# A causal cross-attention layer in one hand-ordered program: another front and side order, transposed scores two steps ahead in the last iteration, last rows scaled by VectorE in two passes

## Chip, cores and metric

One core of one Trainium2 chip. The metric is device time in microseconds (us) of one launch, the median of several runs.

## What is computed

```python
def _L0_xattn_ref(queries, keys, values, Wq, bq, Wk, bk, Wv, bv, gamma, beta):
    B, S, D = queries.shape          # 8, 512, 256; 16 heads of dh = 16
    Q = relu(queries @ Wq.T + bq)    # K, V: the same of keys, values (= ctx)
    scores = einsum('bhqd,bhkd->bhqk', Qh, Kh) / sqrt(dh)
    key_mask = sign(abs(keys.sum(-1)))
    scores = where(key_mask[:, None, None, :] == 0.0, NEG, scores)
    scores = where(tril(ones((S, S))) == 0.0, NEG, scores)
    attn = softmax(scores, axis=-1) * sign(abs(queries.sum(-1)))[:, None, :, None]
    out = einsum('bhqk,bhkd->bhqd', attn, Vh)    # then heads side by side
    out = out + queries
    mean, std = out.mean(-1), std(out, axis=-1, ddof=1)
    return gamma * (out - mean) / (std + EPS) + beta
```

The inputs and the result are float32.

## The kernel before

Each batch of 512 rows is one unit of work. Its scores are computed twice. The plain **scores** (`scores`, L933, banks `ps_s`) serve only for the row maxima, which VectorE takes by `step_max` (L725). The **transposed scores** (`scores_t`, L957, bank `ps_t`) have the maxima already subtracted, as two further rows of the stacked operands, and go through ScalarE's exponential (L565) into `probs`; the **products** with the values (`products`, L988, bank `ps_o`) follow. Both operands are kept as stacks of high and low parts (`stack_K`, `stack_Q`), filled by DMAs that the SyncE queue issues (L307), with rows for the causal blocks (`fixed`), the key mask, and the maxima (L343). A causal matmul of two small tables (L965) closes each score bank.

A batch has 20 steps (`STEPS`), five for each of four groups of heads. The program is written as a loop over iterations t = 0 to 8 and steps m = 0 to 19, once for each engine, and each engine goes through its own instructions in that order. In iteration t TensorE does the plain scores of batch t, and 16 steps behind (`LAG`) the transposed scores and products: from m = 16 those of batch t, before that those of batch t - 1. So iteration 0 has plain scores alone up to step 15, and iteration 8 transposed scores and products alone. In iteration 8 the transposed scores take `ps_t` and the two `ps_s` banks in turn.

At fixed steps stands one **side job** each, named by `SIDE`: V, K and Q are the projections of the next batch (K and Q of iteration t > 0 or batch > 0 are three-term products of high and low parts, L895), O the transposition of a group's output (L912), M that of the maxima (L907), KM that of the key mask (L900), VS the sum of the values (L904). All share the bank `ps_side`; a side job waits until the one before has been read (`held`): O by VectorE (`output_group`), the rest by ScalarE (`evacuate`).

ScalarE evacuates, takes the high parts, and does the exponentials; GpSimd (the tables' POOL) takes low parts (L439 of the projections, L447 of the inputs), prepares the values (`value_sum`: bias, clamp, sums; `values`: times the key mask, into `v_op`), adds the residual to the outputs (`addend`, `residual`), and multiplies and shifts the normalised rows before it issues their DMA (`leave`, L503 to L508). In iteration t its order is: Q low part of batch t, residual(t-2, 3), input low parts of batch t+1, addend(t-1) and residuals, low parts, value sum, values, and at the end leave(t-2). VectorE takes maxima, scales outputs, and does the statistics of batch t-2 in small pieces (`normalise`, at the steps of `NORM`).

The front, before iteration 0: constants are made on GpSimd; `fix_rows` copies the fixed rows into the stacks (VectorE and ScalarE for batch 0, ScalarE within iteration 0 for batch 1, steps of `FIX_STEPS`). TensorE projects the first half of K and Q, the values, then the key mask of batch 0 from VectorE's `no_key`, then the second half.

The end: after the last output group VectorE runs `normalise` of batch 7, ScalarE scales four tiles of rows (L627), VectorE multiplies each by gamma and adds beta (L856, L857), and SyncE issues four DMAs.

## Time and profile before

| | |
|---|---|
| median of 3 runs | 420.64 us (420.29 to 420.75) |
| profiled execution | 424.02 us, its span 422.1 us |
| mean granted TensorE clock | 0.939 |
| TensorE busy | 367.4 us (87%) |
| VectorE busy | 315.4 us (75%) |
| ScalarE busy | 290.5 us (69%) |
| GpSimd busy | 287.1 us (68%) |
| chain that ended last, shares | TensorE 34%, GpSimd 24%, VectorE 19%, ScalarE 11%, issue 8% |

The span is from the first instruction to the last; the 1.9 us to the execution's own time lie around it. Busy shares are means over stages that differ: iterations 0, 7 and 8 lack parts of the others' work. A busy TensorE is one that has matmuls under way, at the granted clock of the moment (1.00 is 2.4 GHz, 0.50 is 1.2). The rows of a timeline give start, duration, engine, line and tile; in square brackets stands how long the engine had been idle, and what released it.

### The profile page before, as it was taken

What the parts mean: (1) busy time and instruction counts of PE and PEld (TensorE: products, weight loads), DVE (VectorE), ACT (ScalarE), POOL (GpSimd) and SP (SyncE); (2) the same over time, 40 slices, a digit from 0 to 9 for tenths busy, and PEclk for the clock granted to TensorE, in tenths of its full rate; (3) what the DMA queues carried; (4) which work ended last, traced back from release to release, by engine and by line L of the source; (5) the groups of instructions that cost most, each with busy time, mean ns of one, the idle gap of its engine ahead of it and who ended that gap; (6) DMA issues with size and microseconds to landing.
All of it is one profiled execution on the core that took longest, in us unless ns stands there. A gap on an engine that the chain in (4) does not pass through costs nothing.

```text
span 422.1 us, 10177 instructions
## 1 busy us (share of the span) xinstructions
PE 367.4 (87%) x3860; PEld 221.3 (52%) x3860; DVE 315.4 (75%) x636; ACT 290.5 (69%) x374; POOL 287.1 (68%) x431
## 2 busy tenths in 40 slices
PE   8668599999999999899989998999989987887850
PEld 7345366656565655556555565566555544443420
DVE  4545477676789886988698877877698859887836
ACT  5278948777777776778767875777777864577641
POOL 6785358666857598839984898659983995105860
PEclk9955689999999999999999998999999997999995
DMA  5685045233522345133514253233513232000111
GB/s 187 139 220 156 0 155 179 79 100 130 177 79 86 121 137 171 51 114 115 181 54 128 82 179 126 72 134 128 180 50 104 68 126 68 2 2 5 51 50 51
DMA packets 28768, 44.70 MB, mean 106 GB/s; under 512 B 4496, under 2 KB 11280, under 8 KB 28720
## 3 DMA queue, kind: packets, MB, share of 16 engines
q1 hardware_dynamic: 26096, 39.07, 28.7%
q0 software_dynamic: 1328, 3.81, 3.2%
q10 hardware_dynamic: 1296, 1.18, 1.0%
q8 instruction: 30, 0.49, 0.5%
q14 instruction: 18, 0.15, 0.1%
HBM read 13.76 MB, written 4.19 MB: 43 GB/s over the span
## 4 chain that ended last, share of the span: by engine, by line
PE 34%; POOL 24%; DVE 19%; ACT 11%; issue 8%; SPq 2%; DMA 1%; POOLq 0%; DVEq 0%; ACTq 0%
DVE block_max L725 9%; PE ps_o L988 8%; PE ps_s L933 6%; PE ps_side L895 5%; PE ps_t L957 4%; POOL v_raw L458 4%; ACT probs L565 4%; POOL y L506 3%; POOL y L503 3%; POOL v_raw L455 3%; PE ps_side L878 3%; POOL v_op L472 3%; ACT stack_Q L639 2%; PE ps_s L965 2%; PE ps_side L912 2%
## 5 line engine op out<-in xcount | busy, mean ns | idle before, releaser
L725 DVE TENSOR_REDUCE block_max<-ps_s 128x8 f32<-128x1024 f32 x160 | 194.4, 1219 | 49.1 <-PE ps_s L965 47.7
L565 ACT ACTIVATE probs<-ps_t 128x1024 f32<-128x1024 f32 x150 | 153.4, 1023 | 75.0 <-PE ps_t L965 73.7
L988 PE MATMUL ps_o<-probs,v_op 128*32 128x512 f32 (+3 forms) x1024 | 89.7, 445 | 5.5 <-ACT probs L565 5.5
L933 PE MATMUL ps_s<-stack_K,stack_Q 53*128 53x384 f32 (+3 forms) x512 | 85.3, 393 | 8.3 <-DMA stack_Q<-parts_q 5.4
L933 PEld LDWEIGHTS ps_s<-stack_K,stack_Q 53*128 53x128 f32 x512 | 43.9, 199 | 67.4 <-issue 53.7
L957 PE MATMUL ps_t<-stack_Q,stack_K 55*128 55x384 f32 (+2 forms) x480 | 66.3, 334 | 7.0 <-ACT probs L565 6.9
L496 POOL TENSOR_TENSOR acc<-acc,base 128x256 f32<-128x256 f32 x31 | 22.7, 731 | 42.1 <-DVE acc L768 41.0
L957 PEld LDWEIGHTS ps_t<-stack_Q,stack_K 55*128 55x128 f32 x480 | 41.1, 189 | 14.9 <-ACT probs L565 13.3
L965 PE MATMUL ps_s<-triangle,select 64*128 64x128 bf16 (+1 forms) x680 | 47.4, 219 | 0.0
L439 POOL TENSOR_TENSOR parts_q<-proj_q,parts_q 128x256 fp32r<-128x256 f32 x30 | 21.2, 729 | 26.4 <-ACT parts_q L594 26.3
L965 PE MATMUL ps_t<-triangle,select 64*128 64x128 bf16 (+1 forms) x600 | 38.6, 207 | 0.0
L988 PEld LDWEIGHTS ps_o<-probs,v_op 128*32 128x32 f32 x1024 | 23.5, 108 | 26.7 <-issue 16.6
L878 PE MATMUL ps_side<-wv_sb,ctxT_sb 128*128 128x257 f32 x112 | 35.4, 443 | 1.2 <-ACT v_sum L620 0.9
L965 PEld LDWEIGHTS ps_s<-triangle,select 64*128 64x128 bf16 x680 | 20.8, 100 | 18.6 <-issue 13.0
L458 POOL TENSOR_SCALAR v_raw<-v_raw 128x256 f32<-128x256 f32 x32 | 28.0, 900 | 3.3 <-DVE no_key L718 2.7
L447 POOL TENSOR_TENSOR in_low_K<-ctxT_sb,in_high_K 128x256 fp32r<-128x256 f32 x28 | 19.5, 724 | 8.7 <-ACT in_high_K L586 8.7
L439 POOL TENSOR_TENSOR parts_k<-proj_k,parts_k 128x256 fp32r<-128x256 f32 x28 | 20.0, 735 | 6.5 <-ACT parts_k L594 6.5
L447 POOL TENSOR_TENSOR in_low_Q<-xT_sb,in_high_Q 128x256 fp32r<-128x256 f32 x28 | 19.7, 735 | 6.6 <-ACT in_high_Q L586 6.5
L878 PEld LDWEIGHTS ps_side<-wv_sb,ctxT_sb 128*128 128x128 f32 x112 | 21.0, 208 | 6.1 <-ACT v_sum L620 1.1
L490 POOL TENSOR_TENSOR base<-base,x_sb 128x256 f32<-128x256 f32 x32 | 22.5, 732 | 0.6
L572 ACT ACTIVATE oT<-ps_o,least_denom 128x512 f32<-128x512 f32 x32 | 21.8, 682 | 1.4 <-PE ps_o L988 1.4
L792 DVE BATCH_NORM_STATS2 stats<-acc 128x6 f32<-128x256 f32 x32 | 11.8, 415 | 14.6 <-POOL acc L496 14.5
(135 smaller groups left out, 613.5 us busy)
## 6 DMA issues: line engine op xcount, KB each, us to landing
stack_K<-parts_k SPq DMA_DIRECT2D x96, 128.0 KB, 2.8
stack_Q<-parts_q SPq DMA_DIRECT2D x92, 128.0 KB, 2.7
ctxT_sb<-in_ctxT SPq DMA_DIRECT2D x8, 512.0 KB, 3.5
xT_sb<-in_xT SPq DMA_DIRECT2D x8, 512.0 KB, 4.2
x_sb<-in_x SPq DMA_DIRECT2D x8, 512.0 KB, 3.5
out<-y POOLq DMA_DIRECT2D x7, 512.0 KB, 4.9
stack_Q<-parts_q ACTq DMA_DIRECT2D x4, 128.0 KB, 5.1
stack_K<-no_key_row SPq DMA_DIRECT2D x32, 8.0 KB
```

Of the source, the lines that this page charges most:

```text
L439: g.tensor_tensor(parts[o][:, 1, c], proj[o][:, c], parts[o][:, 0, c].bitcast(F32), ALU.subtract)\
L447: g.tensor_tensor(low_of[o][:, c, h], in_sb[o][:, c, h], high_of[o][:, c, h].bitcast(F32), ALU.subtract)\
L458: steps.add(g.tensor_scalar(v_raw[:, q, 0:D], v_raw[:, q, 0:D], 0.0, None, ALU.max))
L490: g.tensor_tensor(base[:, q, :], base[:, q, :], x_sb[b % 2][:, q, :], ALU.add).then_inc(base_ready, 1)
L496: g.tensor_tensor(acc[b % 2][:, :, cols], acc[b % 2][:, :, cols], base[:, :, cols], ALU.add)\
L565: nc.scalar.activation(probs[:, slot:slot + 2, :], t_banks(b, j)[:], ACT.Exp, scale=SCALE).then_inc(p_ready, 1)
L725: v.tensor_reduce(dst, ps_s[n % 2][:].rearrange("p b (c k) -> p b c k", k=P), AX.X, ALU.max)\
L878: last = mm(bank[:, 0:D + 1], ctxT_sb[:, c, i * P:(i + 1) * P], wv_sb[:, c, :], start=(c == 0), stop=(c == KC - 1))
L933: mm(banks[:, s, c:c + w], q_s[rows, pair, tile * P:(tile + 1) * P], k_s[rows, pair, 0:w], start=(k == 0), stop=False, skip_group_check=True)
L957: mm(banks[:, s, c:c + w], k_s[rows, pair, tile * P:(tile + 1) * P], q_s[rows, pair, S - w:S], start=(k == 0), stop=False, skip_group_chec ...
L965: last = mm(diagonals(banks[:, s, :], columns, e), select[rows, e, :], triangle[rows, side, :].unsqueeze(1).to_broadcast([SUB, len(columns ...
L988: last = mm(ps_o[r * VC:(r + 1) * VC, S - w:S], v_op[b % 2][:, tile, 4 * group + r, :], probs[:, slot, c:c + w], start=(tile == 0), stop=( ...
```

## The change

In the front: the key mask of batch 0 comes from two matmuls of ones with the context (`KEY_SUMS`), turned into the mask row by VectorE's `first_mask`, and GpSimd issues its DMAs. The rows of `fix_rows` for batch 1, and those of batch 0's second Q half, are copied by GpSimd (`pool_rows`); one of the first two Q copies goes to VectorE. `least_denom` is made later. The multiplication of the values by the key mask goes (`key_mask` is no longer there): GpSimd clamps straight into `v_op`, whose column of ones is written once. In GpSimd's loop `leave(t-3)` stands behind the K input's low part; the value sum stands last. The side order changes: M 1 from step 1 to 3, VS from 6 to 18, M 0 from 11 to 13. In iteration 8 transposed scores are issued two steps ahead of the products, with a side table of its own. The last rows are scaled by VectorE: (acc - mean) * gamma between the pieces of `normalise`, then * rstd + beta.

```diff
-SIDE = {0: ("O", 3), 1: ("M", 1), 2: ("V", 0), 4: ("V", 1), 5: ("O", 0), 6: ("VS", 0), 7: ("V", 2), 9: ("K", 0),
-        10: ("O", 1), 11: ("M", 0), 12: ("Q", 0), 14: ("V", 3), 15: ("O", 2), 16: ("KM", 0), 17: ("K", 1), 19: ("Q", 1)}
+SIDE = {0: ("O", 3), 2: ("V", 0), 3: ("M", 1), 4: ("V", 1), 5: ("O", 0), 7: ("V", 2), 9: ("K", 0), 10: ("O", 1),
+        12: ("Q", 0), 13: ("M", 0), 14: ("V", 3), 15: ("O", 2), 16: ("KM", 0), 17: ("K", 1), 18: ("VS", 0), 19: ("Q", 1)}
+
+SIDE_END = {0: ("O", 3), 1: ("M", 1), 4: ("O", 0), 9: ("O", 1), 14: ("O", 2), 18: ("O", 3)}
+AHEAD = 2
...
@@ gpsimd
+            stack_mask(pool, 0, 0)
+            stack_mask(pool, 0, 1)
             pool.wait_ge(ones_ready, 1)
             max_ones(pool, 0)
...
             def values(b):
+
                 if b >= 2:
                     pool.wait_ge(pv_done, (b - 1) * GROUPS * PV_STEPS)
                 for q in range(NT):
-                    g.tensor_tensor(v_op[b % 2][:, q, :, 0:DH], v_raw[:, q, 0:D].rearrange("p (h d) -> p h d", d=DH),
-                                    key_mask[:, q:q + 1].unsqueeze(2).to_broadcast([P, H, DH]), ALU.mult)\
-                        .then_inc(v_op_ready, 1)
...
+                    g.tensor_scalar(v_op[b % 2][:, q, :, 0:DH], v_raw[:, q, 0:D].rearrange("p (h d) -> p h d", d=DH),
+                                    0.0, None, ALU.max).then_inc(v_op_ready, 1)
...
+            pool.wait_ge(const_ready, N_CONST)
+            pool_rows("Q", 0, 1)
+            low("Q", 0, 1)
+            blank_values(0)
+            pool.wait_ge(read["V"], NT)
+            values(0)
             value_sum(0)
-            steps.done(g.memset(v_op[0][:], 0.0))
-            low("Q", 0, 1)
-            values(0)
             max_ones(pool, 1)
...
+            pool.wait_ge(w_low_ready, 2)
+            for o in "KQ":
+                pool_rows(o, 1, 0)
+            blank_values(1)
             for t in range(B):
...
                 if b < B:
                     input_low("K", b)
+                if t >= 3:
+                    leave(t - 3)
                 if t >= 1:
                     addend(t - 1)
                     residual(t - 1, 0)
...
-                    value_sum(b)
+                    add_bias(b)
                 if t >= 1:
                     residual(t - 1, 2)
                 if b < B:
+                    steps.wait()
+                    if t == 0:
+                        for o in "KQ":
+                            pool_rows(o, 1, 1)
+                    values(b)
                     low("K", b, 1)
-                    values(b)
-                if 2 <= t < B - 1:
-                    leave(t - 2)
+                    value_sum(b)
             residual(B - 2, 3)
             leave(B - 3)
             addend(B - 1)
             residual(B - 1, 0)
-            leave(B - 2)
             residual(B - 1, 1)
+            leave_scaled(B - 2)
             residual(B - 1, 2)
+            leave_shifted(B - 2)
...
@@ scalar
-            fix_rows(put, "Q", 0, 0)
+            fix_rows(put, "Q", 0, 0, (0,))
...
-                    if t == 0 and m in FIX_STEPS:
-                        fix_rows(put, *FIX_STEPS[m])
...
-            for q in range(NT):
-                scale_rows(B - 1, q)
...
@@ vector
+            dve.wait_ge(w_in["G"], N_W)
             for step in range(4 + NEWTON):
                 normalise(B - 1, step)
-            dve.wait_ge(w_in["G"], N_W)
+                if step == 2:
+                    steps.done(v.tensor_scalar(means[:], two_means[:], 0.5, None, ALU.mult))
+                if 3 <= step < 3 + NT:
+                    q = step - 3
+                    steps.add(v.scalar_tensor_tensor(out=y_last[:, q, :], in0=acc[(B - 1) % 2][:, q, :],
+                                                     scalar=means[:, q:q + 1], in1=gamma_sb[:],
+                                                     op0=ALU.subtract, op1=ALU.mult))
+            steps.wait()
+            dve.wait_ge(norm_ready, B)
             for q in range(NT):
-                dve.wait_ge(y_ready, (B - 1) * NT + q + 1)
-                steps.done(v.tensor_tensor(y_last[:, q, :], y_last[:, q, :], gamma_sb[:], ALU.mult))
-                v.tensor_tensor(y_last[:, q, :], y_last[:, q, :], beta_sb[:], ALU.add).then_inc(last_scaled, 1)
+                v.scalar_tensor_tensor(out=y_last[:, q, :], in0=y_last[:, q, :], scalar=rstd[:, q:q + 1], in1=beta_sb[:],
+                                       op0=ALU.mult, op1=ALU.add).then_inc(last_scaled, 1)
...
@@ tensor
+            def transposed_step(j):
+                if j < STEPS:
+                    scores_t(B - 1, j)
+                    causal_t(B - 1, j)
+
+
+            for j in range(STEPS - LAG, STEPS - LAG + AHEAD):
+                transposed_step(j)
+            for m in range(LAST_STEP + 1):
+                j = m + STEPS - LAG
+                transposed_step(j + AHEAD)
+                if j < STEPS:
+                    products_after(B - 1, j)
+                elif j == STEPS:
+                    products(B - 1, GROUPS - 1, 2)
+                job, b = side_of(B, m)
+                if job:
+                    side(job, b)
```

GpSimd's instructions between the second batch's ones (L292, L297) and the input's low parts of iteration 0; before:

```order
L292 DMA stack_K<-ones 2x32x128 x2
L517 TENSOR_TENSOR w_low_K<-wk_sb,w_high_K 128x512
L517 TENSOR_TENSOR w_low_Q<-wq_sb,w_high_Q 128x512
L519 MEMSET v_op 128x2048
L447 TENSOR_TENSOR in_low_K<-ctxT_sb,in_high_K 128x256 x4
```

and now:

```order
L297 DMA stack_K<-ones 2x32x128 x2
L538 TENSOR_TENSOR w_low_K<-wk_sb,w_high_K 128x512
L538 TENSOR_TENSOR w_low_Q<-wq_sb,w_high_Q 128x512
L290 CAST stack_K<-fixed_k 4x2048 x2
L290 CAST stack_Q<-fixed_q 5x2048 x2
L488 MEMSET v_op 128x2048
L489 MEMSET v_op 128x64
L452 TENSOR_TENSOR in_low_K<-ctxT_sb,in_high_K 128x256 x4
```

Four copies of the fixed rows and a small memset now stand ahead of the K input's low part.

GpSimd at the border between two iterations in the middle (y is the normalised output, `parts_q` the Q low part that opens an iteration); before:

```order
L439 TENSOR_TENSOR parts_k<-proj_k,parts_k 128x256 x2
L472 TENSOR_TENSOR v_op<-v_raw,key_mask 128x16x16 x4
L475 COPY v_op<-key_mask 128x64
L503 TENSOR_TENSOR y<-y,gamma_sb 128x256 x4
L506 TENSOR_TENSOR y<-y,beta_sb 128x256 x4
L508 DMA out<-y 128x4x256
L439 TENSOR_TENSOR parts_q<-proj_q,parts_q 128x256 x2
L496 TENSOR_TENSOR acc<-acc,base 128x4x64
```

and now, from the opening of iteration 3:

```order
L444 TENSOR_TENSOR parts_q<-proj_q,parts_q 128x256 x2
L508 TENSOR_TENSOR acc<-acc,base 128x4x64
L452 TENSOR_TENSOR in_low_K<-ctxT_sb,in_high_K 128x256 x4
L519 TENSOR_TENSOR y<-y,gamma_sb 128x256 x4
L524 TENSOR_TENSOR y<-y,beta_sb 128x256 x4
L526 DMA out<-y 128x4x256
L494 TENSOR_SCALAR uniform<-factor 128x4
L497 TENSOR_TENSOR base<-v_sum,uniform 128x256 x4
```

The passes over y and their DMA stood ahead of the Q low part and the residual; they now stand behind both and behind the K input's low part, ahead of the addend.

TensorE in the last iteration, from the second step of a group's products (`ps_o`, 384 and 128 columns) over the output's transposition (`ps_side`) to the group's last products (256 columns); before:

```order
L988 MATMUL ps_o<-probs,v_op 32x384 x4
L988 MATMUL ps_o<-probs,v_op 32x128 x4
L912 MATMUL ps_side<-ident,oT 128x128 x4
L957 MATMUL ps_t<-stack_Q,stack_K 128x512 x2
L965 MATMUL ps_t<-triangle,select 128x64 x4
L988 MATMUL ps_o<-probs,v_op 32x256 x4
```

and now, from the group's first products (512 columns) on:

```order
L1029 MATMUL ps_o<-probs,v_op 32x512 x4
L998 MATMUL ps_t<-stack_Q,stack_K 128x512 x2
L1006 MATMUL ps_t<-triangle,select 128x64 x4
L949 MATMUL ps_side<-ident,oT 128x128 x4
L998 MATMUL ps_s<-stack_Q,stack_K 128x512 x2
L1006 MATMUL ps_s<-triangle,select 128x64 x4
L1029 MATMUL ps_o<-probs,v_op 32x384 x4
L1029 MATMUL ps_o<-probs,v_op 32x128 x4
L998 MATMUL ps_s<-stack_Q,stack_K 128x384 x2
L998 MATMUL ps_s<-stack_Q,stack_K 128x128 x2
L1006 MATMUL ps_s<-triangle,select 128x2x64 x4
L1029 MATMUL ps_o<-probs,v_op 32x256 x4
```

The same products, with the transposed scores of the next group's first three steps now between them; the products still come once per group behind the copy of the group before.

## Rows read from the trace of the kernel before

**Rows 1.** Windows: busy us of each engine, PEclk the granted clock, DMA share.
```profile
core 0: us, PE busy (x) PEld busy (x) DVE busy (x) ACT busy (x) POOL busy (x), PEclk, DMA share, GB/s
24.40:67.60 43.20, 36.17 (x229) 22.77 (x229) 26.70 (x36) 32.83 (x33) 26.08 (x36) 0.67 0.46 135
42.10:51.30 9.20, 4.56 (x20) 2.89 (x20) 4.68 (x12) 9.09 (x6) 2.79 (x4) 0.69 0.00 0
110.60:154.30 43.70, 42.82 (x483) 26.04 (x482) 37.78 (x77) 33.68 (x46) 29.71 (x46) 1.00 0.33 112
154.30:337.60 183.30, 173.10 (x1923) 104.83 (x1922) 150.02 (x302) 135.48 (x184) 144.02 (x217) 0.99 0.36 115
337.60:380.60 43.00, 35.58 (x437) 19.86 (x436) 34.37 (x70) 25.12 (x32) 18.27 (x29) 0.92 0.15 49
380.60:407.60 27.00, 20.31 (x257) 10.27 (x253) 16.99 (x49) 18.78 (x22) 20.43 (x30) 1.00 0.08 29
```
**Rows 2.** Timeline, ScalarE and TensorE in iteration 0: start, duration, instruction, idle before.
```profile
46.74 3.84 ACT L639 ACTIVATE stack_Q<-fixed_q 5x2048 fp32r<-5x2048 f32 x2
...
51.34 0.42 PE L907 MATMUL ps_side<-ident,max_parts 128*64 128x128 f32 x1 [4.69 <-ACT proj_k L581]
```
**Rows 3.** Timeline, GpSimd and VectorE, from the end of iteration 4 into 5.
```profile
250.51 2.79 POOL L506 TENSOR_TENSOR y<-y,beta_sb 128x256 f32<-128x256 f32 x4
253.60 0.83 POOL L508 DMA_DIRECT2D out<-y  x1 [0.30 <-POOL y L506]
254.45 1.42 POOL L439 TENSOR_TENSOR parts_q<-proj_q,parts_q 128x256 fp32r<-128x256 f32 x2
...
256.59 0.75 DVE L792 BATCH_NORM_STATS2 stats<-acc 128x6 f32<-128x256 f32 x2 [2.68 <-POOL acc L496]
```
**Rows 4.** Timeline, GpSimd ahead of batch 1's K projection, and that projection.
```profile
25.40 1.41 POOL L439 TENSOR_TENSOR parts_q<-proj_q,parts_q 128x256 fp32r<-128x256 f32 x2 [1.53 <-ACT parts_q L594]
...
26.78 2.31 POOL L472 TENSOR_TENSOR v_op<-v_raw,key_mask 128x256 f32<-128x256 f32 x4
...
30.64 1.28 POOL L517 TENSOR_TENSOR w_low_K<-wk_sb,w_high_K 128x512 fp32r<-128x512 f32 x1
...
33.11 1.80 POOL L519 MEMSET v_op<- 128x2048 f32 x1
34.98 2.77 POOL L447 TENSOR_TENSOR in_low_K<-ctxT_sb,in_high_K 128x256 fp32r<-128x256 f32 x4
...
42.10 0.79 PE L895 MATMUL ps_side<-in_high_K,w_high_K 128*128 128x512 f32 x1 [0.31 <-ACT v_raw L607]
```
**Rows 5.** Lines L414 and L458: duration ns min/median/max, starts; VectorE's casts in the timeline.
```profile
L414 POOL CAST ident_b<-ident x1: 289/289/289, 6.3 to 6.3; 128x128 bf16<-128x128 f32 x1
L458 POOL TENSOR_SCALAR v_raw<-v_raw x32: 834/850/2526, 15.1 to 332.3; 128x256 f32<-128x256 f32 x32
14.80 2.54 DVE L285 CAST stack_K<-fixed_k 4x2048 fp32r<-4x2048 f32 x2
```
**Rows 6.** Timeline of iteration 8, TensorE and ScalarE, one group of the drain.
```profile
392.21 0.64 PE L988 MATMUL ps_o<-probs,v_op 128*32 128x256 f32 x8
...
393.25 0.68 ACT L572 ACTIVATE oT<-ps_o,least_denom 128x512 f32<-128x512 f32 x1
...
394.98 1.07 PE L988 MATMUL ps_o<-probs,v_op 128*32 128x512 f32 x8 [1.18 <-ACT probs L565]
...
398.73 0.66 PE L912 MATMUL ps_side<-ident,oT 128*128 128x128 f32 x4
...
399.32 0.50 PE L957 MATMUL ps_s<-stack_Q,stack_K 55*128 55x512 f32 x2
...
399.83 0.64 PE L988 MATMUL ps_o<-probs,v_op 128*32 128x256 f32 x8
```
**Rows 7.** Timeline of the tail, VectorE and the SyncE queue.
```profile
410.55 1.41 DVE L792 BATCH_NORM_STATS2 stats<-acc 128x6 f32<-128x256 f32 x4
...
415.44 0.16 DVE L818 SCALAR_TENSOR_TENSOR shift<-two_means,rstd 128x4 f32<-128x4 f32 x1
...
417.60 2.71 SPq L392 DMA_DIRECT2D out<-y_last  x4
...
419.53 0.42 DVE L857 TENSOR_TENSOR y_last<-y_last,beta_sb 128x256 f32<-128x256 f32 x1
```

More of the change, by code:

```diff
@@ L235, in xattn @@
         mask_in = [sem(f"mask_in{i}") for i in range(2)]
+        first_mask_in = [sem(f"first_mask_in{i}") for i in range(2)]
         v_clipped = sem("v_clipped")
@@ L293, in max_ones, with stack_mask @@
                               ones[0:PARTS, :].unsqueeze(1).to_broadcast([PARTS, PAIRS * NT, P])).then_inc(ones_in[i], 16)
+        def stack_mask(eng, b, hf):
+            eng.wait_ge(read["KM"], nth("KM", b))
+            if b >= 2:
+                eng.wait_ge(t_full, (b - 2) * STEPS + (hf + 1) * STEPS // 2)
+            for s in range(2):
+                row = s * SUB + MASK_ROW
+                eng.dma_start(stack["K"][b % 2][row:row + 1, hf * 4:hf * 4 + 4, :].bitcast(F32),
+                              no_key_row[:].unsqueeze(1).to_broadcast([1, PAIRS // 2, S])
+                              ).then_inc(mask_in[hf] if b > 0 else first_mask_in[hf], 16)
         def stack_half(eng, o, b, hf, chosen=(0, 1)):
@@ L450, in value_sum @@
             def value_sum(b):
-                pool.wait_ge(read["V"], nth("V", b, NT - 1))
-                pool.wait_ge(mask_ready, 2 * (b + 1))
-                if b >= 1:
-                    for q in range(NT):
-                        steps.add(g.tensor_tensor(v_raw[:, q, 0:D], v_raw[:, q, 0:D], bv_sb[:, 0:D], ALU.add))
-                    steps.wait()
-                for q in range(NT):
-                    steps.add(g.tensor_scalar(v_raw[:, q, 0:D], v_raw[:, q, 0:D], 0.0, None, ALU.max))
-                steps.wait()
+                clipped = v_op[b % 2][:, :, :, 0:DH]
+                pool.wait_ge(v_op_ready, V_OP * (b + 1))
                 if b >= 1:
@@ L466, in value_sum, with pool_rows, add_bias @@
                     .then_inc(v_sum_ready, 1)
+            def pool_rows(o, i, hf):
+                fix_rows(g.tensor_copy, o, i, hf)
+                pool.wait_ge(fixed_in[o][i][hf], 2)
+            def add_bias(b):
+                pool.wait_ge(read["V"], nth("V", b, NT - 1))
+                pool.wait_ge(mask_ready, b)
+                for q in range(NT):
+                    steps.add(g.tensor_tensor(v_raw[:, q, 0:D], v_raw[:, q, 0:D], bv_sb[:, 0:D], ALU.add))
             def values(b):
@@ L518, in _ @@
                     .then_inc(w_low_ready, 1)
-            steps.done(g.memset(v_op[1][:], 0.0))
+            pool.wait_ge(w_low_ready, 2)
+            for o in "KQ":
+                pool_rows(o, 1, 0)
+            blank_values(1)
             for t in range(B):
@@ L675, in _ @@
                         evacuate(job, b)
-            for q in range(NT):
-                scale_rows(B - 1, q)
         @block.vector
@@ L946, in scores_t @@
                 elif late in (1, 2):
-                    pe.wait_ge(s_read, B * STEPS)
+                    pe.wait_ge(s_read, B * STEPS + late - 2)
                 elif late > 2:
@@ L1010, in _ @@
             project(0)
+            for c in range(KC):
+                last = mm(KEY_SUMS, ones[:, 0:1], ctxT_sb[:, c, :], start=(c == 0), stop=(c == KC - 1))
+            last.then_inc(made["KM"], 1)
             pe.wait_ge(const_dve, 2)
@@ L1013, in _ @@
                 side(("V", i), 0)
+            pe.wait_ge(read["KM"], 1)
+            project(1)
             pe.wait_ge(const_ready, N_CONST)
-            side(("KM", 0), 0)
-            project(1)
-            for t in range(B + 1):
+            for t in range(B):
                 for m in range(STEPS):
-                    if t < B:
-                        scores(t, m)
+                    scores(t, m)
                     b, j = transposed(t, m)
@@ L1028, in _ @@
                         products_after(b, j)
-                    elif j == 0 and t == B:
-                        products(B - 1, GROUPS - 1, 2)
                     job, b = side_of(t, m)
```

98 lines of the change are left out of this document (49 added, 49 removed).

## Prediction

> **What bounds the kernel now.** I read the windows by stage first. Reading the first scores of each iteration as its start, iteration 0 takes 43.2 us though it has few transposed scores and no outputs; its granted clock is 0.67 in the mean (1.2 GHz for two thirds of it, 2.4 for the rest), and in one stretch of 9.2 us TensorE is busy 4.56 [rows 1]. Iteration 2 takes 43.7 us with TensorE busy 42.82 at clock 1.00: it is bound by TensorE. Iterations 3 to 6 do the same work per iteration but take 183.3 us together, 45.8 each, with TensorE busy 173.1: 2.5 us idle in each. Iteration 7 takes 43.0 with 35.58 busy, the last one (transposed scores and products alone) 27.0 with 20.31 busy. So what can be won lies in four places: iteration 0, the gap of 3 to 6, the drain, and the tail behind it.
>
> The waits tell whose gaps these are. In iteration 0 ScalarE's Copies of the fixed rows, 1.9 us each, stand ahead of the K evacuation, and TensorE's transpose of the maxima waits 4.69 us for that [rows 2]. In iterations 3 and later GpSimd, behind the eight passes over y and its DMA, reaches the Q low part at 254.45 and the residual behind that; VectorE has waited 2.68 us for it with the statistics, and its next maximum, which frees a scores bank, is queued behind [rows 3].
>
> **Front, iteration 0.** Of ScalarE's twelve Copies eleven leave it (one goes to VectorE, ten to GpSimd, counting those of batch 0's second Q half; the order shows them as CAST on GpSimd, 2048 elements each), the key mask of batch 0 is made from its own two matmuls, and the identity's work leaves the path of the second projections. ScalarE does one Copy instead of two before the first evacuation, so everything up to the first scores starts about 1.5 us earlier (a Copy of 1.9, less what the projection itself holds back; an estimate). This gain is covered by what follows: GpSimd. The K projection of batch 1 stands at step 9 in both orders and needs in_low_K. Before: Q low part at 25.40, in_low_K from 34.98 for 2.77, K projection at 42.10 [rows 4]. Now between the same two GpSimd steps stand, more than before: a memset of v_op[0], 1.8 [rows 4]; two small memsets, 0.4; four clamps at 0.85 in place of four products of 0.58 and a copy, +0.8 [rows 4, 5]; the three adds of the value sum, 1.9 at the rate of 1.28 per 512 elements; four CASTs.
>
> What is a CAST of 2048 elements on GpSimd? The rows give 0.29 for a CAST of 128 and 0.85 for a clamp of 256 (5.4 for 2048, with 0.2 fixed) [rows 5], 1.80 for a memset of 2048 and 1.28 for a subtraction of 512 (4.5 for 2048) [rows 4]. I take 1.95, by the CAST row and the memset: a CAST of 128 stands at 0.29, so its rate per element is nothing like the clamp's 2.5 ns. Ends 1.8 and 5.4. The page "GPSIMD Engine Reference" of the Trainium skill, section Engine selection, calls one-input operations roughly line-rate; at its 1.2 GHz that would be an estimated 1.7 us and this term 1.0 smaller. The clamp, also one input, does not agree with it here.
>
> So: 1.8 + 0.4 + 0.8 + 1.9 + 7.8 = 12.7, less the 1.5 earlier start: 11.2. in_low_K ends at 34.98 + 2.77 + 11.2 = 48.9, with gaps 49.5, and TensorE, which by then has nothing else to do, starts the K projection at 49.5 instead of 42.10: +7.4. From there the ScalarE wait is gone, -4.7 [rows 2]; the value sum's product comes to step 18, +0.4; the queue before VectorE is empty by then, -0.5 (both estimates): **+2.6**. The two CASTs of batch 0 are hidden: GpSimd's constants end at 10.5, its six DMA issues at some 0.8 [rows 3] by 16.4, and it would otherwise wait for the Q evacuation until 23.9 (25.40 less 1.5). The four of the second half stand behind the bias, and K's second half is needed only at step 10 of iteration 1, some 15 us later. If the CASTs cost 5.4, the four alone add 13.8.
>
> The fixed rows and mask of batch 0 meet one more thing: one clamp took 2.526 us against a median of 0.85, the first at 15.1 beside two VectorE CASTs of 2.54 together [rows 5]. Masks are now issued by GpSimd beside such CASTs; a delay of the 2.5 us that these take lies before the first scores' own rows. The rule behind it is in "SBUF — State Buffer" of the Trainium skill (Who interferes with whom): a VectorE cast in a two-port mode holds GpSimd's port, descriptor writing for its DMAs included. The trace agrees for the clamp; no run so far shows it for the DMAs.
>
> **Middle, iterations 1 to 7.** GpSimd loses four products and a copy per batch, gains nothing, and the passes over y move behind the residual and in_low_K of the next iteration. The Q low part and residual(t-2, 3) then come 6.4 us earlier (2.79 for each four of the eight passes, 0.83 for the DMA issue) [rows 3]; the Q projection is at step 19, so they can't come before about 4.5 us into the iteration, and VectorE wants the residual at step 3, about 7.5 us in. The wait goes. What is late next: addend(t-1) now stands behind the passes and ends about 19.5 us in; in_low_Q about 23, wanted at step 12, 26 us in. Covered by 3 us. The transposes of the maxima and the value sum no longer follow an output step directly, whose bank VectorE still reads. Price: iteration 2, the one without the passes, is the pattern: 4 x 43.7 = 174.8 against 183.3 [rows 1]: **-8.5**. The four iterations' mean clock is 0.99, where iteration 2 has 1.00; I take that to come with the same gap. Iterations 1 and 2 gain the side waits alone: **-0.5**. Iteration 7 has the GpSimd wait as well, but TensorE and ScalarE alternate there on one bank, so only part shows: **-1.5** (0 to -2.1).
>
> **Drain.** Transposed scores go out two steps ahead; three banks were already used in turn. Per group of five the chain before is [rows 6]: products' last step ends 392.85; copy from 393.25, one exponential behind it, products' first step at 394.98; from there to the next last step's end, 400.47, 5.49. Sum 7.62. After: the copy starts at once (0.25 less), but one transposed score (0.5) now stands ahead of the first products, and from those on TensorE has no wait: 1.07 + 0.5 + 0.66 + 0.5 + 1.07 + 0.5 + 0.64 = 4.94. Sum 0.15 + 1.73 + 0.5 + 4.94 = 7.3, by overlapped starts 7.2. The loop through copy_output and the exponential behind it stays, as the order excerpt shows. Three groups save 0.4 each, the last another 1.0 for it has no scores left to issue; the first loses 1.1, since three scores now go out before its last products and the copy waits for those. **-1.3** (0 to -4.5). VectorE scales batch 6 at step 7, where it waits for the output DMA that leaves the buffer; it blocks one output group, read before TensorE wants the bank.
>
> **Tail.** Into the chain of 4.9 us from the statistics to shift [rows 7] go one small operation, 0.2, and four passes of 256 elements, 0.38 each as they overlap: +1.7. Behind shift, ScalarE's pass (1.05 to VectorE's start) and eight VectorE passes end at 419.95; now four passes, 1.5, with four DMA issues close behind the first: ready for the last issue after 2.2 instead of 4.5. **-0.6** (+0.6 to -1.2).
>
> **Sum:** 2.6 - 8.5 - 0.5 - 1.5 - 1.3 - 0.6 = -9.8. The profiled execution took 424.02 us (span 422.1), so 414.2 on its own scale; it stands 3.4 over the median 420.64 of the runs, which becomes **410.8**.
>
> **Rivals.** (A) The change is slower because GpSimd becomes the gate of iteration 0. At the subtraction's rate a CAST is 4.5 us: the four add 10.2, and the two before the Q low part overrun their 7.5 us of slack by 1.5: 422.5. It turns the sign from 4.3 us a CAST on. For it: the clamp's row; against it: the CAST row. 0.07. (B) The gap of iterations 3 to 6 is half replaced: at the new places the maxima stand between two values' projections and the value sum between the K and Q projections, each waiting for ScalarE; and the addend behind the y passes. Half of 8.5 lost: 415.1. Against it: ScalarE is busy 33.7 of 43.7. 0.17. (C) The drain is bound by TensorE's work alone, 20.3 busy plus end waits of 2: -4.6 instead of -1.3: 407.5. For it: ScalarE 18.8 busy of 27. Against it: the loop through the copy. 0.12. (D) Front free: GpSimd's chain shorter than I add up, iteration 0 gains 3: 405.2. 0.04. That the change does nothing in the middle is excluded by the order. Forecast, 408.5 to 413.5: 0.60.
>
> **Numbers.** About 0.2% (0.8 us) can be told from no change. Faster by more: 0.60 + 0.17 + 0.12 + 0.04 = 0.93, less 0.02 for mixes of A and B: 0.91. Slower: A less its milder part, 0.06; same 0.03. The range reaches into B with a dearer CAST and to C: 405.5 to 417.
>
> **What would show it.** CASTs on GpSimd near 1.95; K projection of batch 1 near 49.5 behind in_low_K; iterations 3 to 6 at 43.7 with no wait of the statistics for the residual; groups of the drain at 7.2; shift to the end about 4.3. It is wrong if the CASTs take over 4 us, if iterations stay at 45.6, or if the drain's groups fall to 6.5.

## The result and the profile after

The changed kernel takes 430.68 us in the median (428.87 to 430.99), the kernel before 420.69 beside it: some 10 us slower. The ratio of the runs is 1.021, interval [1.0149, 1.0271]: slower, clear of the noise, though whether by more or less than 2% stays open. The forecast was 410.8, faster by 10; the time is outside its range.

The profiled execution of after took 430.66 (span 428.9), its median. The profiled execution of before took 424.02, some 3.3 over its median, so the two traces show 6.8 of the 10 us; the rest is in how executions of the kernel before differ (below: its iterations 0, 5 and 7).

The windows of after, from one iteration's first scores to the next; they answer to [rows 1]. The first row is iteration 0, the next ones 2 to 7 (7 without its last 1.3 us), the last the drain:

```profile
core 0: us, PE busy (x) PEld busy (x) DVE busy (x) ACT busy (x) POOL busy (x), PEclk, DMA share, GB/s
22.50:72.80 50.30, 37.08 (x227) 23.22 (x227) 26.33 (x33) 14.03 (x22) 40.25 (x42) 0.59 0.44 116
116.40:160.60 44.20, 43.36 (x481) 26.24 (x480) 37.48 (x77) 33.79 (x46) 27.42 (x41) 1.00 0.34 111
160.60:206.70 46.10, 43.30 (x481) 26.23 (x480) 38.57 (x76) 33.81 (x47) 33.72 (x50) 1.00 0.36 115
206.70:254.30 47.60, 44.84 (x481) 27.22 (x480) 38.56 (x76) 33.85 (x47) 33.43 (x49) 0.96 0.35 116
254.30:302.00 47.70, 44.96 (x483) 27.29 (x482) 38.60 (x77) 33.94 (x47) 34.04 (x51) 0.96 0.35 114
302.00:349.60 47.60, 44.84 (x481) 27.22 (x480) 38.49 (x75) 33.79 (x47) 33.65 (x50) 0.96 0.32 103
349.60:389.10 39.50, 33.40 (x437) 18.96 (x436) 34.58 (x71) 25.45 (x32) 17.31 (x26) 1.00 0.16 51
389.10:414.40 25.30, 20.40 (x259) 10.45 (x253) 17.50 (x49) 18.49 (x22) 17.01 (x26) 1.00 0.06 23
```

Stage by stage against before:

| stage | before, us | after, us | difference | forecast |
|---|---|---|---|---|
| end of iteration 0 | 67.56 | 72.85 | +5.3 | +2.6 |
| iterations 1 and 2 | 43.0, 43.7 | 43.6, 44.2 | +1.1 | -0.5 |
| iterations 3 to 6 | 183.3 | 189.0 | +5.7 | -8.5 |
| iteration 7, from its first scores to the last maximum | 44.3 | 40.8 | -3.5 | -1.5 |
| drain, last maximum to last products | 25.7 | 24.1 | -1.6 | -1.3 |
| tail, to the end of the span | 14.6 | 14.4 | -0.2 | -0.6 |

So the miss is the middle, with 14 us, and the front and iterations 1 and 2 with 2.7 and 1.6 more; iteration 7 gave back 2. Before's 183.3 holds one slow iteration: 3, 4 and 6 take 45.6 each at a granted clock of 1.00, iteration 5 takes 46.6 at 0.96. In before_drain and before_tail, whose code is the same up to there, all four take 45.6.

**The middle.** GpSimd's timeline in iteration 5, which starts at 254.35, and TensorE's row at step 12 (start, duration, instruction, idle before and its releaser); it answers to [rows 3]:

```profile
257.01 1.43 POOL L444 TENSOR_TENSOR parts_q<-proj_q,parts_q 128x256 fp32r<-128x256 f32 x2 [1.03 <-ACT parts_q L624]
258.40 0.73 POOL L508 TENSOR_TENSOR acc<-acc,base 128x256 f32<-128x256 f32 x1
263.64 2.79 POOL L452 TENSOR_TENSOR in_low_K<-ctxT_sb,in_high_K 128x256 fp32r<-128x256 f32 x4 [4.52 <-ACT in_high_K L616]
266.40 2.79 POOL L519 TENSOR_TENSOR y<-y,gamma_sb 128x256 f32<-128x256 f32 x4
...
275.98 2.79 POOL L502 TENSOR_TENSOR base<-base,x_sb 128x256 f32<-128x256 f32 x4
...
279.60 2.77 POOL L452 TENSOR_TENSOR in_low_Q<-xT_sb,in_high_Q 128x256 fp32r<-128x256 f32 x4
```
```profile
282.51 0.66 PE L932 MATMUL ps_side<-in_high_Q,w_high_Q 128*128 128x512 f32 x1 [1.90 <-POOL in_low_Q L452]
```

The residual that VectorE waited for is early now (258.40, 4.0 us into the iteration), as forecast, and GpSimd then stands still for 4.52 us: in_low_K subtracts ScalarE's rounded input, and ScalarE rounds it at step 3. All that is queued behind in_low_K, the passes over y first, starts at 266.40 instead of near 259. The Q low part of the input ends 28.0 us into the iteration; TensorE wanted it at 26.3 and waits 1.90. In the kernel before, GpSimd came to in_low_K 11.1 us into the same iteration, later than the rounding, and waited for nothing:

```profile
256.52 2.79 POOL L447 TENSOR_TENSOR in_low_K<-ctxT_sb,in_high_K 128x256 fp32r<-128x256 f32 x4
```

What follows TensorE's wait in iteration 5 of after is a lower granted clock, in windows around it:

```profile
272.00:280.00 8.00, 7.88 (x92) 4.48 (x90) 7.69 (x22) 6.24 (x8) 7.32 (x13) 1.00 0.18 69
280.00:284.00 4.00, 2.10 (x14) 1.58 (x15) 3.69 (x6) 1.54 (x2) 4.00 (x7) 0.83 0.88 259
284.00:288.00 4.00, 4.00 (x31) 2.14 (x31) 1.41 (x3) 2.02 (x3) 0.42 (x1) 0.75 0.20 66
288.00:292.00 4.00, 4.00 (x54) 2.70 (x52) 3.38 (x8) 3.43 (x7) 2.48 (x4) 1.00 0.18 58
```

TensorE is busy all of 284 to 288 but its clock is a mix of 2.4 and 1.2 GHz (0.75), and it gets through 31 matmuls: the projection's take 0.63 us, 1.2 GHz, where they take 0.39 or 0.40 at 2.4. The same stretch of iteration 3, from 190.32 on, holds 46 matmuls at clock 1.00. So the lower clock is not in every iteration with the wait. All four of iterations 3 to 6 have it (1.96, 1.91, 1.90, 1.92 us); iteration 3 keeps 43.3 us of busy time and loses the wait alone, iterations 4 to 6 have 44.9 and lose 3.4 each. The waits, 7.7 us together, and the clock, 4.6, are the 12 us that run 1 below takes away. Why iteration 3 was spared is not shown.

**The front.** GpSimd's, TensorE's and SyncE's rows of iteration 0; they answer to [rows 2, 4]:

```profile
46.23 2.77 POOL L452 TENSOR_TENSOR in_low_K<-ctxT_sb,in_high_K 128x256 fp32r<-128x256 f32 x4
```
```profile
49.15 0.77 PE L932 MATMUL ps_side<-in_high_K,w_high_K 128*128 128x512 f32 x1 [9.64 <-POOL in_low_K L452]
...
57.39 0.63 PE L932 MATMUL ps_side<-in_high_Q,w_low_Q 128*128 128x512 f32 x1
58.91 0.42 PE L944 MATMUL ps_side<-ident,max_parts 128*64 128x128 f32 x1
...
63.55 0.73 PE L998 MATMUL ps_t<-stack_Q,stack_K 55*128 55x512 f32 x2
```
```profile
59.66 1.45 SPq L358 DMA_DIRECT2D stack_Q<-max_rows  x2
```

The K projection starts at 49.15 (forecast 49.5), after 9.64 us in which TensorE had nothing; its matmuls and the Q projection's take 0.63, 1.2 GHz, as they did before, and the maxima, which stand behind the Q projection in the new side order, are transposed at 58.91. The first transposed scores come 14.4 us after the K projection. Before it was 17.1, from 42.10 [rows 4] to this row:

```profile
59.23 0.44 PE L957 MATMUL ps_t<-stack_Q,stack_K 55*128 55x512 f32 x2
```

**Drain and tail.** ScalarE in one group of the drain, [rows 6] after the change, then VectorE and SyncE's queue at the end, [rows 7] after the change:

```profile
402.17 0.69 ACT L602 ACTIVATE oT<-ps_o,least_denom 128x512 f32<-128x512 f32 x1 [2.22 <-PE ps_o L1029]
402.76 1.93 ACT L595 ACTIVATE probs<-ps_s 128x1024 f32<-128x1024 f32 x2
...
409.24 0.69 ACT L602 ACTIVATE oT<-ps_o,least_denom 128x512 f32<-128x512 f32 x1 [1.81 <-PE ps_o L1029]
```
```profile
424.20 0.16 DVE L842 SCALAR_TENSOR_TENSOR shift<-two_means,rstd 128x4 f32<-128x4 f32 x1
424.28 0.48 DVE L887 SCALAR_TENSOR_TENSOR y_last<-acc,means,gamma_sb 128x256 f32<-128x256 f32 x1
424.83 1.67 DVE L893 SCALAR_TENSOR_TENSOR y_last<-y_last,rstd,beta_sb 128x256 f32<-128x256 f32 x4
```
```profile
425.34 1.83 SPq L396 DMA_DIRECT2D out<-y_last  x4
```

A group of the drain is 409.24 - 402.17 = 7.1 (forecast 7.2, before 7.6). The last DMAs are issued by 427.17, 2.8 us behind the end of shift (before 417.60 + 2.71 - 415.60 = 4.7), but shift is later: the statistics start at 417.98, so 6.4 from there to shift's end, where before needed 5.05 (410.55 to 415.60). And the statistics start 3.4 us behind the last products, 3.0 before, which takes up most of what is left.

### The profile page after: what moved, and what is told of

Its sections match the earlier page's. It is cut to its first block, busy times and chain, and to the rows that moved or that the text cites. A ratio compares the mean times of both kernels' runs of the same rounds, so it can differ in the third digit from the quotient of the medians.

```text
span 428.9 us, 10142 instructions
## 1 busy us (share of the span) xinstructions
PE 373.8 (87%) x3860; PEld 224.7 (52%) x3860; DVE 324.0 (76%) x630; ACT 267.8 (62%) x358; POOL 291.3 (68%) x407
## 4 chain that ended last, share of the span: by engine, by line
PE 50%; POOL 23%; issue 11%; ACT 8%; DVE 4%; DMA 2%; SPq 1%; ACTq 0%; DVEq 0%; POOLq 0%
PE ps_side L932 10%; PE ps_o L1029 10%; PE ps_s L974 8%; PE ps_t L998 7%; ACT probs L595 5%; PE ps_side L915 3%; POOL in_low_K L452 3%; PE ps_side L949 3%; POOL base L502 3%; POOL y L524 3%; POOL y L519 3%; POOL in_low_Q L452 3%; PE ps_s L1006 3%; POOL base L497 2%; PE ps_t L1006 2%
## 5 line engine op out<-in xcount | busy, mean ns | idle before, releaser
L1029 PE MATMUL ps_o<-probs,v_op 128*32 128x512 f32 (+3 forms) x1024 | 88.6, 441 | 0.0
L998 PE MATMUL ps_t<-stack_Q,stack_K 55*128 55x384 f32 (+2 forms) x480 | 67.3, 338 | 9.7 <-ACT probs L595 6.7
L998 PEld LDWEIGHTS ps_t<-stack_Q,stack_K 55*128 55x128 f32 x480 | 41.1, 188 | 22.7 <-ACT probs L595 19.5
L452 POOL TENSOR_TENSOR in_low_K<-ctxT_sb,in_high_K 128x256 fp32r<-128x256 f32 x28 | 19.5, 725 | 22.7 <-ACT in_high_K L616 22.6
L444 POOL TENSOR_TENSOR parts_k<-proj_k,parts_k 128x256 fp32r<-128x256 f32 x28 | 19.9, 732 | 14.9 <-ACT parts_k L624 14.9
L483 POOL TENSOR_SCALAR v_op<-v_raw 128x256 f32<-128x256 f32 x32 | 26.3, 846 | 0.2
L476 POOL TENSOR_TENSOR v_raw<-v_raw,bv_sb 128x256 f32<-128x256 f32 x28 | 18.2, 684 | 8.8 <-DVE no_key L737 8.8
L932 PE MATMUL ps_side<-in_high_K,w_high_K 128*128 128x512 f32 x28 | 13.0, 465 | 12.1 <-POOL in_low_K L452 9.6
```

What stands on the lines that cost most here:

```text
L444: g.tensor_tensor(parts[o][:, 1, c], proj[o][:, c], parts[o][:, 0, c].bitcast(F32), ALU.subtract)\
L452: g.tensor_tensor(low_of[o][:, c, h], in_sb[o][:, c, h], high_of[o][:, c, h].bitcast(F32), ALU.subtract)\
L483: g.tensor_scalar(v_op[b % 2][:, q, :, 0:DH], v_raw[:, q, 0:D].rearrange("p (h d) -> p h d", d=DH), 0.0, None, ALU.max).then_inc(v_op_read ...
L932: last = mm(bank, w[kind][:, c, cols], a[kind][:, c, :], start=(c == 0 and k == 0), stop=(c == KC - 1 and k == 2))
L998: mm(banks[:, s, c:c + w], k_s[rows, pair, tile * P:(tile + 1) * P], q_s[rows, pair, S - w:S], start=(k == 0), stop=False, skip_group_chec ...
L1029: last = mm(ps_o[r * VC:(r + 1) * VC, S - w:S], v_op[b % 2][:, tile, 4 * group + r, :], probs[:, slot, c:c + w], start=(tile == 0), stop=( ...
```

## The experiments

Each ratio is to runs of the kernel before, taken beside it (medians 420.7 to 422.1).

Theory: (1) the middle's loss is the order on GpSimd: the passes over y stand behind an instruction that must wait for ScalarE anyway; (2) the front's loss is where the four CASTs of batch 1's first half stand. Rivals: the new side order; GpSimd's sum of work; the passes' length wherever they stand.

**1. The passes ahead of in_low_K in the changed kernel (leave_first).**

```diff
-                if b < B:
-                    input_low("K", b)
                 if t >= 3:
                     leave(t - 3)
+                if b < B:
+                    input_low("K", b)
```

> The changed kernel with leave(t-3) ahead of the K input's low part instead of behind it. Theory (GpSimd stands idle 4.5 us for ScalarE's in_high_K with the passes over y behind it, so the addend and in_low_Q come late and TensorE waits 2.0 us for in_low_Q at step 12, with the clock lower after it): iterations 3 to 6 fall from 46.1, 47.6, 47.6, 47.7 to about 44 each, total near 418. Rival (the new neighbours of the side jobs, or GpSimd's amount of work, cost the time): iterations stay at 47.6, total within 2 us of the changed kernel.

Measured: 418.71 us, ratio 0.9913 [0.9875, 0.9952]. Its GpSimd timeline in iteration 5 (start 249.17), and the window of iteration 4:

```profile
253.21 0.73 POOL L508 TENSOR_TENSOR acc<-acc,base 128x256 f32<-128x256 f32 x1
253.90 2.79 POOL L519 TENSOR_TENSOR y<-y,gamma_sb 128x256 f32<-128x256 f32 x4
...
260.70 2.79 POOL L452 TENSOR_TENSOR in_low_K<-ctxT_sb,in_high_K 128x256 fp32r<-128x256 f32 x4
```
```profile
204.98:249.17 44.19, 43.35 (x482) 26.25 (x482) 37.65 (x76) 33.89 (x47) 33.52 (x49) 1.00 0.39 123
```

The same work fits into the time in which GpSimd stood still, in_low_Q ends at 272.75 and TensorE no longer waits. Iterations 3 to 6 take 44.2 each at clock 1.00, 176.8 against 189.0. The addend ends 19.9 us into the iteration and in_low_Q 23.6, where the prediction had them. Exchanging two calls is worth 12 us, so (1) holds.

**2. The rounding two steps earlier (k_step1).** The changed kernel with one number altered: `IN_STEPS = {1: "K", 8: "Q"}`.

> The changed kernel, with ScalarE's rounding of the next K input at step 1 of the iteration instead of step 3, nothing else. Theory: GpSimd's in_low_K waits 4.5 us for that rounding, and the passes over y wait behind it. The rounding comes some 4.3 us earlier, the Q low part ends near 23.9 us into the iteration instead of 28.1, TensorE's wait of 2.0 us for it goes: iterations 3 to 6 at about 44.2, time 418 to 420.5. Rival (GpSimd's own work is what is too long there, and the place of the passes decides only through that): 428 to 431.

Measured: 421.29 us, ratio 0.9977 [0.9955, 0.9999]. The passes stay behind in_low_K, but that waits less:

```profile
211.67 2.80 POOL L452 TENSOR_TENSOR in_low_K<-ctxT_sb,in_high_K 128x256 fp32r<-128x256 f32 x4 [1.32 <-ACT in_high_K L616]
214.43 2.80 POOL L519 TENSOR_TENSOR y<-y,gamma_sb 128x256 f32<-128x256 f32 x4
```

The wait is 1.32 instead of 4.52, TensorE's wait for in_low_Q is gone, and iterations 3 to 6 take 44.6. The rival (GpSimd's own work is too long there) falls: both ways of removing the idle time close the gap. It comes out 0.8 over its range; ScalarE's rounding at step 1 delays the exponentials a little (from 160 to 350 TensorE waits for them 2.8 us, in run 1 it was 1.6).

**3. The passes' place alone, in the kernel before.** Once behind in_low_K, as the change has it (before_leave_moved), once ahead of it (before_leave_first); nothing else of the change:

```diff
+                if t >= 3:
+                    leave(t - 3)
                 if b < B:
                     input_low("K", b)
...
-                if 2 <= t < B - 1:
-                    leave(t - 2)
```

> The kernel before with only the place of the passes over y changed: leave(t-3) behind the K input's low part and leave(t-2) at the end gone. Theory: the wait of the statistics for the residual goes (2.7 us of VectorE), but in_low_Q comes late as in the changed kernel, so iterations 3 to 6 stay within 1 us of 45.6 or rise to 47, total 419 to 426. Rival (the place of the passes is harmless, as the prediction had it): iterations 3 to 6 at 43.7, total near 413.

> The kernel before, with the passes over y of batch t-3 ahead of in_low_K of iteration t (behind the last residual) instead of at the end of the iteration before; nothing else. Theory: the passes fill GpSimd's wait for ScalarE's rounding and cost nothing there, the residual's wait (2.7 us per iteration) goes: iterations 3 to 6 at 43.7 to 44.0 instead of 45.6, time 414.5 to 416 (ratio 0.984). Rival (the middle's gap is only closed with the products and the copy gone from GpSimd): 420 to 422.

Behind: 422.45, ratio 1.0012 [0.998, 1.0044], iterations 3 to 6 at 46.9, 46.9, 45.4, 47.0, and TensorE waits 1.23 to 1.24 us for in_low_Q in all four; at 45.4 the granted clock stayed at 1.00, in the other three it was 0.96. Ahead (the diff shown): 413.02 us, ratio 0.9788 [0.9749, 0.9828]. A window of its iteration 3:

```profile
151.90:195.90 44.00, 42.80 (x481) 26.03 (x480) 38.10 (x77) 33.73 (x47) 36.16 (x55) 1.00 0.40 123
```

44.0 in each of the four against 45.8: 7.2 us of the 8.5 that the forecast gave the whole middle, by one moved call (6.4 against the 45.6 of an iteration at full clock). The time is 1.5 under its range of 414.5 to 416; the iterations came nearly as expected (43.7 to 44.0), and iteration 7, of which the expectation said nothing, fell to 40.2. The products and the copy that GpSimd loses in the change (here still there, 36.16 busy) contributed nothing to the middle: side_back below, without them, has 44.0 as well.

**4. The four first-half copies behind the Q low part (rows_later, and both = with run 1's edit).**

```diff
-            for o in "KQ":
-                pool_rows(o, 1, 0)
...
                 if b < B:
                     input_low("Q", b)
+                if t == 0:
+                    pool.wait_ge(in_low["Q"], 2 * KC)
+                    for o in "KQ":
+                        pool_rows(o, 1, 0)
```

> The changed kernel with the four copies of batch 1's first-half fixed rows moved on GpSimd from ahead of iteration 0 to behind the Q input's low part. Theory (GpSimd's chain gates iteration 0): batch 1's K projection starts near 41.5 instead of 49.15 and iteration 1 about 6 us earlier, total near 424.5. Rival (the clock or the row transfers gate iteration 0): the K projection comes earlier, but iteration 1 starts less than 3 us earlier.

> Both edits. If the two causes are separate, the gains add up: near 412, some 2% under the kernel before. If one hides the other, over 416.

Measured: 426.77 (ratio 1.0117) and 415.24 (0.9836 [0.9784, 0.9887]). In rows_later the K projection is at 40.86, but iteration 1 starts at 68.55, only 4.3 earlier where 6 were expected. SyncE's queue and TensorE show the next link:

```profile
45.17 8.79 SPq L322 DMA_DIRECT2D stack_K<-parts_k  x6
54.01 1.45 SPq L358 DMA_DIRECT2D stack_Q<-max_rows  x2
```
```profile
57.08 0.70 PE L1000 MATMUL ps_t<-stack_Q,stack_K 55*128 55x512 f32 x2 [3.52 <-DMA stack_Q<-max_rows]
```

The CASTs (43.5 to 51.3) now hold up the K low part; SyncE's second set of stack_K DMAs waits for that, and behind them, in order, the DMAs of batch 0's maxima, ready since 51. Gains add: 12.0 and 3.9 alone, 15.4 together. Both runs miss their expected times, by 2.3 and 3.2, mostly because the front gave 4.3 and not 6.

**5. The side order of before (side_back).** `both` with `SIDE` as before (maxima at steps 1 and 11, value sum at 6).

> The kernel 'both' (passes over y ahead of in_low_K, four CASTs of the first half behind the Q low part) with the side order of before: maxima at steps 1 and 11, value sum's product at 6. If the new side order is what makes iterations 1 to 6 half a us longer each (44.2 against 43.7 in iteration 2), they fall to 43.1 and 43.7 and the time to about 412.3. If the longer iterations come from something else, 415.2 as 'both'; if the new order really saved waits (as the forecast said of iterations 1 and 2), 416 to 418.

Measured: 412.91, ratio 0.9778 [0.9749, 0.9807]. Iterations 1 to 6 take 43.0, 43.7, 44.05, 44.0, 44.0, 44.0 (both: 43.6, 44.2, 44.15, 44.2, 44.2, 44.2). The new order costs 0.6 and 0.5 in the first two and 0.1 to 0.3 in the others: 1.9 us in all. Iteration 7 takes 40.8 in every trace with it and 40.2 in those with the old order where the passes are moved too and the clock is full (41.7 here, at 0.96): another 0.6. The side wait that the forecast named is indeed gone (0.4 us before the maxima in iteration 2), but three times in that iteration the transposed scores now start 0.61 or 0.62 us behind the plain ones they follow, where side_back has 0.34 to 0.38: 0.8 us lost for 0.4 saved, which is nearly the half us.

**6. Where the four copies stand (rows_scalar, rows_last).** On side_back: the four back on ScalarE, at steps 5 and 7 of iteration 0 (the calls on GpSimd go), or on GpSimd behind both low parts of batch 1.

```diff
+FIX_STEPS = {5: ("K", 1, 0), 7: ("Q", 1, 0)}
...
+                    if t == 0 and m in FIX_STEPS:
+                        fix_rows(put, *FIX_STEPS[m])
                     job, b = side_of(t, m)
```

> The kernel 'side_back' (passes over y first, side order of before), with batch 1's four copies of the first half given back to ScalarE, at steps 5 and 7 of iteration 0, where it idles 2.5 us at a time; the second half's stay on GpSimd. In 'side_back' the four CASTs stand from 43.7 to 51.5 ahead of the low parts, SyncE's stack DMAs wait for these until 54.2, and the maxima's DMAs behind them. Theory (that chain is the rest of the front's loss): K projection stays near 41, low K part near 45.5, the first transposed scores some 5 us earlier, iteration 1 starts near 64.5 instead of 68.2: time about 409. Rival (TensorE at 1.2 GHz bounds the front by then): starts 67 to 68, time 412 to 413.

> As 'rows_scalar', but the four copies stay on GpSimd and go behind the low parts of K and Q of batch 1. Same theory: low parts near 45 and 51 instead of 51.5 and 53, iteration 1 starts near 65, time about 409.5; GpSimd's clamps of batch 1 and value sum end a little later than in 'side_back', before they are wanted. If GpSimd's sum of work is the limit instead of its order: 412 to 413.

rows_scalar: **404.10 us**, ratio 0.9591 [0.9551, 0.9632], five us better than expected. rows_last: 412.60, ratio 0.9785 [0.9754, 0.9815], as side_back and where its rival (GpSimd's sum of work) had it, not the 409.5 of the theory. Windows of rows_scalar: the part that answers to the 24 us from 49 on in after, then all of iteration 0.

```profile
41.00:60.00 19.00, 16.49 (x145) 10.57 (x147) 16.05 (x28) 10.35 (x16) 15.35 (x17) 1.00 0.37 125
...
21.80:59.60 37.80, 30.20 (x227) 19.09 (x227) 26.09 (x34) 21.33 (x26) 33.54 (x38) 0.82 0.58 152
```

Iteration 0 takes 37.8 us, where side_back needs 46.7, after 50.3 and before 43.2 [rows 1]. From the K projection on, 145 matmuls, nearly the same ones, run at clock 1.00 throughout: 16.49 us busy, where after has 22.97 at 0.68 (window 49 to 73) and side_back 22.96 for 143 at 0.70 (41 to 68.2). No wait of TensorE in this stretch is over 0.9 us. The surplus over the expectation is this: the clock was assumed as it was, and here it is full from the K projection on. The waits and the clock changed together, so their shares are not separated.

rows_last starts iteration 1 nearly as early, at 60.7, and loses all of it within that iteration, which takes 51.3. The bias stands behind four CASTs and the clamps behind all eight; ScalarE waits for the clamps, and TensorE for ScalarE:

```profile
73.04 0.39 ACT L639 ACTIVATE v_raw<-ps_side 128x257 f32<-128x257 f32 x1 [6.67 <-POOL v_op L483]
```
```profile
74.39 0.80 PE L1000 MATMUL ps_t<-stack_Q,stack_K 55*128 55x384 f32 x4 [5.49 <-ACT probs L597]
```

So moving the four copies within GpSimd only moves the loss; with all eight on it GpSimd is busy without a gap from 51 to 80. Given to ScalarE, busy 14 of the 50 us of iteration 0 in after, they cost little: TensorE waits once, 1.83 us at 37.07, for ScalarE's evacuation behind the first two copies, but the K projection starts at 41.20, as in side_back (41.05). In rows_scalar GpSimd is busy 33.5 of 37.8, and four remain on it.

**7. Drain and tail alone, in the kernel before.** before_drain takes over `AHEAD`, `SIDE_END` and the loop behind the last batch; before_tail the two passes of four instructions each on VectorE instead of ScalarE's four and VectorE's eight.

> The kernel before with the drain of the change alone: transposed scores of the last iteration two steps ahead of the products, its own order of output steps. Forecast for this part -1.3, the two traces showed -1.6 in the changed kernel: ratio 0.996 to 0.997. If the drain's gain was the clock's or the front's: 1.000.

> The kernel before with the last rows scaled by VectorE in two passes and nothing else of the change. Forecast for this part -0.6 (+0.6 to -1.2); the two traces showed -0.15. Theory: the four passes beside the statistics and the one small operation cost what the end saves: ratio 0.998 to 1.000.

Measured: before_drain 419.84, ratio 0.9971 [0.9943, 0.9998]; before_tail 421.81, ratio 0.9995 [0.9969, 1.002], within the measurement. In the traces the drain's stretch, last maximum to last products, is 25.72 us in every kernel with the old drain (four of them) and 24.1 to 24.2 in every one with the new (nine), so this part is -1.55 whatever surrounds it. The tail from there to the end is 14.0 in before_tail, 14.5 to 14.7 with the old code (four traces) and 14.4 to 14.5 with drain and tail both new: -0.1 to -0.6.

## Why the prediction failed, step by step

**The step that failed** is the middle's "addend(t-1) now stands behind the passes and ends about 19.5 us in; in_low_Q about 23, wanted at step 12, 26 us in. Covered by 3 us." GpSimd's steps were added up as if it were never idle once it was early. But in_low_K can't start before ScalarE's rounding, which ends 9.2 us into the iteration, and the passes stand behind it. Measured: addend ends 24.4 us in, in_low_Q 28.0, wanted at 26.3 as said. A slack of 3 us was a lateness of nearly 2. The durations were added up rightly: with the wait filled (run 1) the two end 19.9 and 23.6 us in. The kernel before hid this: its GpSimd came to in_low_K at 256.52, so late that the rounding was done, and no row shows a wait. Runs 1 and 2 and both halves of run 3 show the cause from four sides.

**The size of the middle** was otherwise right: with the order put right, iterations 3 to 6 take 44.2 (new side order) or 44.0 (old), against a forecast 43.7; they don't quite reach iteration 2's time. The clock belongs to the loss too: in three of the four iterations the wait of 1.9 us came with 1.5 more of TensorE's busy time. The prediction read before's mean of 0.99 as part of the gap of all four; it is 0.96 in iteration 5 and 1.00 in the others. The forecast had rival (B) for "the addend behind the y passes", with half of the gain lost, 415.1, and kept the sign; its place was right and its price a third of the true one.

**The front**: CAST 1.95 was right (1.88 to 1.89 away from VectorE's casts; 2.1 in the mean for stack_Q with the first two, which take up to 2.72), and so was the K projection at 49.5 (49.15). The first scores came 1.9 us earlier (forecast 1.5). Rival (A) is excluded by the CASTs' row. What failed is the term "-4.7" for ScalarE's wait, taken as if the rest of the stretch would stay as it was. From the K projection to the first transposed scores it was 17.1 and is 14.4, 2.7 less. The wait of 4.69 is gone, but the 63 matmuls of the stretch were 12.14 us busy at a granted clock of 0.67 before and are 13.85 at 0.50 now: behind its 9.64 us without work TensorE runs all of it at 1.2 GHz. That is 1.7 of the 2.0 us that are missing. From there to iteration 1 it takes 1.0 longer (the value sum's product, and the first transposed scores still at 1.2 GHz). 7.05 - 2.7 + 1.0 = +5.3. That GpSimd's added work at this place is the cause is shown by runs 4 and 6. No run shows the terms +0.4 and -0.5 by themselves.

**Iterations 1 and 2** were to gain 0.5 "from side waits alone" and lost 1.1. Run 5 shows that the side order does it: the old order gives 43.0 and 43.7 back. A wait was counted as saved, and what the jobs delay at their new steps was put at nothing.

**Iteration 7** gained 3.5, not 1.5. Before, the granted clock was 0.92 there, after 1.00. before_leave_first, where only the passes were moved, has 40.2 as well. Up to there before_drain and before_tail have the code of before: the iteration took 44.3 at 0.92 in before_drain, too, and 42.6 at clock 1.00 in before_tail. So some 1.7 of before's 44.3 is the clock, which differs from execution to execution, and the change itself is worth 1.9 (42.6 to 40.8), within the forecast's 0 to 2.1. Executions of before differ in the front as well (iteration 1 starts between 65.2 and 68.6 in five traces of the same code). Between the executions of before (424.02) and before_tail (419.30) the front makes 1.5 us, iterations 3 to 6 make 0.9, iteration 7 makes 1.6 and the tail 0.6; that is where before's profiled execution can stand 3.3 over its median.

**Drain** -1.3: measured -1.55, with groups of 7.1 for 7.2 (the parts named in the prediction add up to -1.2). **Tail** -0.6: measured -0.2 in the change, -0.5 to -0.6 in before_tail. Both lie within their ranges, and the drain refutes rival (C). Rival (D), a front that gains, is refuted by iteration 0.

Put together: with the passes over y in front, the side order of before and four of the copies back on ScalarE, the rest of the change gives 404.1 us, 4% faster than before, where the change as it was made is 2% slower.

## What to carry to other kernels

When a step is moved to the front of an in-order engine's queue, look up for each instruction around it when its *inputs* are made, not only when its output is wanted: an input that was always there in the old trace shows no wait, because the engine used to be late. Put work that waits for nobody (here the passes over y) ahead of work that waits for another engine. In a start-up phase give spare copies to the engine that idles, and count what stands behind them in every queue that waits for them, the DMA queue's order included.
